# A graph layer with attention and experts: W1 applied before the aggregation, and context from projected value rows

## The edit

The product of xn and W1 is taken first, by token tiles, as rows z, and split into halves `zz`; then (A+I) z is the input of the relu, in 12 blocks. Four of the blocks stand in the query loop, four behind it, four in the first tiles of the W2 layer. The natural halves of xn (`xn`) are gone, on ScalarE and on GpSimd. The values are projected as rows (`vn`), beside the counting of edges, and the context is the product of key weights and value rows, by head pairs of 128 columns. The division of the keys by their sum moves to the context; b2 is folded into the value bias, so GpSimd no longer adds it to X. Buffers and the order of weight loads follow. The norm of x is done in groups of 2, 3 and 5 tiles instead of 5 and 5.

```diff
-        LN_GROUPS = (range(0, 5), range(5, T))
+        LN_GROUPS = (range(0, 2), range(2, 5), range(5, T))
@@ gpsimd
-            for t in range(T):
-                pool.wait_ge(xnh_ok, t + 1)
-                pool.tensor_tensor(xn[1][:, t, :], xnf[:, t, :], xn[0][:, t, :], ALU.subtract).then_inc(xnl_ok, 1)
-            for t in range(T):
-                pool.tensor_tensor(X[:, t, 0:D], X[:, t, 0:D], bc[:, R_B2:R_B2 + D], ALU.add).then_inc(xb_ok, 1)
@@ tensor
+            def z_rows(t):
+                pe.wait_ge(tr_free, t + 1)
+                if t >= 3:
+                    pe.wait_ge(z_free, t - 2)
+                for k in range(K4):
...
+                    mm = three(ps[:, 5 + t % 3, :], [xt[h][:, k, t * P:(t + 1) * P] for h in range(2)],
+                               [wg1[:, h, k, :] for h in range(2)], k == 0, k == K4 - 1)
+                mm.then_inc(z_done, 1)
...
+            for t in range(1, T):
+                if t + 3 < T:
+                    turn_x(t + 3)
+                z_rows(t)
...
+            for t in range(T):
+                v_rows(t)
+                count_group(q)
...
-            def keys_xn(m, ts):
-                for t in ts:
-                    mm = three(ps[:, PB + m, :], [xn[s][:, t, m * P:(m + 1) * P] for s in range(2)],
-                               [e_nat[s][:, t, :] for s in range(2)], t == 0, t == T - 1)
-                return mm
...
+            def agg(i):
+                m, n0, n = AGG[i]
+                pe.wait_ge(a_free, i - 1) if i >= 2 else pe.wait_ge(at_ok, T)
...
+                for a in range(T):
+                    for s in range(2):
+                        mm = pe.matmul(o, zz[:, a, s, m * P:(m + 1) * P], at[:, a, n0:n0 + n],
+                                       start=(a == 0 and s == 0), stop=(a == T - 1 and s == 1))
+                mm.then_inc(a_done, 1)
...
+            q_rows(0)
...
             for p in range(K4):
-                for k in range(K4):
-                    mm = three(ps[:, PB, p * P:(p + 1) * P], [gt[s][:, k, p * P:(p + 1) * P] for s in range(2)],
-                               [wt[:, WV, s, k, p * P:(p + 1) * P] for s in range(2)], k == 0, k == K4 - 1)
+                for t in range(T):
+                    mm = three(ps[:, PB, p * P:(p + 1) * P], [e_nat[s][:, t, p * P:(p + 1) * P] for s in range(2)],
+                               [vn[s][:, t, p * P:(p + 1) * P] for s in range(2)], t == 0, t == T - 1)
...
+            q_rows(1)
...
-            pe.wait_ge(w_lo, 8)
-            with pe.Fori(0, K4) as m:
-                for c, (n0, n) in enumerate(CH):
-                    pe.wait_ge(pj_free, FREE0 + J_1 + NCH * m + c - 1)
-                    for k in range(K4):
-                        mm = three(ps[:, PB + 1 + c, 0:n], [wt[:, WG1, s, k, bass.ds(m * P, P)] for s in range(2)],
-                                   [xt[s][:, k, n0:n0 + n] for s in range(2)], k == 0, k == K4 - 1)
-                    mm.then_inc(pj_done, 1)
...
+            for t in range(2, T):
+                q_rows(t)
+                turn_q(t - 2)
+                if t % 2:
+                    agg(a)
+                    a += 1
+            turn_q(T - 2)
+            agg(a)
+            turn_q(T - 1)
+            for a in range(a + 1, 2 * K4):
+                agg(a)
...
             for g in range(T // 2):
                 for t in range(2 * g, 2 * g + 2):
                     rows_2(t)
+                    if g < 2:
+                        agg(2 * K4 + t)
@@ scalar
+            for t in range(2, T):
+                q_turned(t - 2)
+                q_exps(t)
+                if i < W_G2:
...
+                    w_part(i)
+                    i += 1
+                if t % 2:
+                    a_relu(a)
+                    a += 1
@@ vector
+            def z_low(t):
+                dve.wait_ge(z_hi, t + 1)
+                dve.scalar_tensor_tensor(zz[:, t, 1, :], ps[:, 5 + t % 3, :], ZS / WS, zz[:, t, 0, :],
+                                         ALU.mult, ALU.subtract).then_inc(z_free, 1)
...
+            for t in range(2, T):
+                q_first(t)
+                if t == 2:
+                    identities(range(T))
+                q_turned(t - 2)
+                if i < W_G2:
+                    w_part(i)
+                    i += 1
+                q_second(t)
+                if t % 2:
+                    a_low(a)
+                    a += 1
```

More of the change, by code:

```diff
@@ L51 @@
 HS = 0.125
-KS = 4096.0
+KS = 1024.0
+ZS = 4.0
 EPS = 1e-5
@@ L100, in build @@
         token_rows = nc.dram_tensor("token_rows", (NPAD, ROW), F32, kind="Internal").ap()
-        AT_W, E_W, KF_W, XT_W = ATW * T // 2, T * D, 2 * NPAD, K4 * NPAD
-        one = sb("one", [P, AT_W + E_W + KF_W + XT_W])
+        AT_W, E_W, KF_W, XT_W, W_W = ATW * T // 2, T * D, 2 * NPAD, K4 * NPAD, K4 * D
+        O_G1, O_WK, O_KF = 0, W_W, 2 * W_W
+        O_KEYS = O_KF + KF_W
+        O_OHB = O_KEYS + 2 * SPAN
+        O_OHK = O_OHB + GCH * P
+        O_WV = O_OHK + 1024
+        O_WQ = O_WV + W_W
+        O_XT = O_WQ + W_W
+        EX_W = NE * 2048
+        O_G2 = EX_W
+        assert O_G2 >= O_XT and O_G2 + W_W == O_XT + XT_W and GCH * KEYS <= 1024
+        zone = sb("zone", [P, O_XT + XT_W])
+        one = sb("one", [P, AT_W + E_W])
         two = sb("two", [P, 2 * XT_W])
@@ L115, in build, with weight @@
         e_nat = halves(one, AT_W, E_W, "p (t n) -> p t n", t=T)
[L116 to L122, removed]
+        qt = halves(one, AT_W, E_W, "p (k n) -> p k n", k=K4)
+        kf = zone[:, O_KF:O_KF + KF_W].rearrange("p (r n) -> p r n", r=2)
+        ctxf = zone[:, O_KF + K4 * D:O_KF + K4 * D + D].rearrange("p (k n) -> p k n", k=K4)
+        keys = zone[:, O_KEYS:O_OHB].bitcast(F16).rearrange("p (s n j) -> p s n j", s=2, j=2)
+        ohb = zone[:, O_OHB:O_OHK].bitcast(F16).rearrange("p (c n) -> p c n", c=2 * GCH)
+        ohk = zone[:, O_OHK:O_OHK + GCH * KEYS].bitcast(F16).rearrange("p (c n) -> p c n", c=2 * GCH)
+        xt = halves(zone, O_XT, XT_W, "p (k n) -> p k n", k=K4)
+        ffw = zone[:, 0:EX_W].bitcast(F16).rearrange("p (e s n) -> p e s n", e=NE, s=4)
+        ffh = zone[:, 0:EX_W].bitcast(F16).rearrange("p (e s n) -> p e s n", e=2 * NE, s=2)
+        def weight(start):
+            return zone[:, start:start + W_W].bitcast(F16).rearrange("p (s k n) -> p s k n", s=2, k=K4)
+        wg1, wk_, wv_, wq_, wg2 = (weight(o) for o in (O_G1, O_WK, O_WV, O_WQ, O_G2))
+        b2b = one[:, 0:NE * D]
+        tail = one[:, NE * D:NE * D + 2048]
         xft = [halves(tail, s * 512, 512, "p (k n) -> p k n", k=K4) for s in range(2)]
@@ L143, in build @@
         b1s = sb("b1s", [P, K4])
-        qf = sb("qf", [P, 2, D])
-        QR = 4
-        qs = [qf[:, s, :] for s in range(2)] + [kf[:, 0, s * D:(s + 1) * D] for s in range(2)]
+        QR = 3
+        qf = sb("qf", [P, QR, D])
+        qs = [qf[:, s, :] for s in range(QR)]
+        rf = bc[:, R_BV:R_BV + 2 * D].rearrange("p (s n) -> p s n", s=2)
         YR = 4
@@ L170, in build @@
         vpe, sd, rstd, nwt = (sm(T) for _ in range(4))
-        scr = one
+        scr = one[:, AT_W:AT_W + E_W]
         etab = scr[:, 0:ECF].bitcast(I32).rearrange("p (g n) -> p g n", g=RP)
@@ L183, in build @@
         flag = sm(1, I32)
-        gen = qf.rearrange("p s n -> p (s n)")
+        gen = two[:, 0:6 * ECF]
         ge_i = gen[:, 0:2 * ECF].bitcast(I32).rearrange("p (s n) -> p s n", s=2)
@@ L267, in _, with load @@
         def _(sp):
+            def load(i):
+                if i >= 2:
+                    sp.wait_ge(w_lo, i - 1)
+                sp.dma_start(staged(i), LOADS[i][0]).then_inc(w_in[i % 2], 16)
             for s, (a, b) in enumerate(XG):
                 sp.dma_start(X[:, a:b, 0:D], x[a * P:b * P, :].rearrange("(t p) n -> p t n", p=P)).then_inc(x_in[s], 16)
+                if s < 2:
+                    load(s)
             sp.wait_ge(pad_zero, 1)
             sp.dma_start(X[0:LAST, T - 1, 0:D], x[(T - 1) * P:N, :]).then_inc(x_in[2], 16)
[L272 to L286, removed]
+            for i in range(2, W_ALL):
+                load(i)
+            sp.wait_ge(a_done, KB)
             sp.dma_start(b2b, b2f.partition_broadcast(P)).then_inc(b2f_in, 16)
@@ L416, in _, with v_rows, q_rows, turn_q @@
                             turn_e(m - 1, 2)
-            def q_rows(t, s):
-                pe.wait_ge(pj_free, FREE0 + J_Q + t - 1)
-                for k in range(K4):
[L422 to L426, removed]
+            def v_rows(t):
+                if t < 3:
+                    pe.wait_ge(kp_free, KB + t - 2)
+                else:
+                    pe.wait_ge(v_free, t - 2)
+                for k in range(K4):
+                    mm = three(ps[:, 5 + (T + KB + t) % 3, :], [xt[h][:, k, t * P:(t + 1) * P] for h in range(2)],
+                               [wv_[:, h, k, :] for h in range(2)], k == 0, k == K4 - 1)
+                mm.then_inc(v_done, 1)
+            pe.wait_ge(w_lo, W_V + 2)
+            q = KB - 1
```

(216 more changed lines are left out.)

526 lines of the change are left out of this document (211 added, 315 removed).

## The computation

```python
xn = layernorm(x)
# graph branch: A[d, s] = number of edges s -> d
g = relu((xn + A @ xn) @ W1 + b1) @ W2 + b2
# linear attention, by heads
q = softmax(xn @ Wq.T + bq, over the 64 of a head) * 64 ** -0.5
k = softmax(xn @ Wk.T + bk, over the tokens)
v = xn @ Wv.T + bv
mix = q @ (k.T @ v)              # per head
x = x + g + mix
# one expert of eight per token
xf = layernorm(x); s = softmax(xf @ Wg + bg); e = argmax(s)
out = x + max(s) * (relu(xf @ w1[e] + b1f[e]) @ w2[e] + b2f[e])
```

## Baseline

| what | us |
|---|---|
| median of 3 runs (lowest, highest) | 367.07 (366.71, 368.54) |
| the profiled execution, its span | 366.85, 365.1 |
| TensorE matmuls busy | 288.1 (79%) |
| VectorE, ScalarE, GpSimd busy | 240.7, 173.2, 74.0 |
| mean granted clock of TensorE | 0.911 |
| all 240 matmuls of (A+I) xn | 42.4 |
| one weight half: ScalarE, VectorE (means) | 1.05, 1.22 |

### Its profile

One profiled execution on the slowest core, in us unless ns is written; L12 is line 12 of the kernel. 1 busy time (PEld: TensorE's weight loads), 2 busy tenths in 40 slices (PEclk: granted clock), 3 DMA queues, 4 the chain that ended last, 5 costly groups with the idle time before them and its releaser, 6 DMA issues.

```text
span 365.1 us, 6532 instructions
## 1 busy us (share of the span) xinstructions
PE 288.1 (79%) x2159; PEld 179.3 (49%) x2159; DVE 240.7 (66%) x470; ACT 173.2 (47%) x418; POOL 74.0 (20%) x72
## 2 busy tenths in 40 slices
PE   0405779998888979989999999698995219999991
PEld 0404346665444435555555554264564117777760
DVE  2999977778877637544543266457777714888882
ACT  1434654779888832223432377722111215666630
POOL 0075890001222210000000000000000043466542
PEclk9965598999999989999999999899998556999998
DMA  7430403000000003001543045566111034244510
GB/s 274 164 119 1 117 0 81 36 0 2 0 4 0 0 0 117 0 2 57 161 129 112 2 118 171 168 236 230 57 59 57 4 78 124 79 135 143 169 58 0
DMA packets 17306, 29.79 MB, mean 82 GB/s; under 512 B 3627, under 2 KB 8107, under 8 KB 17152
## 3 DMA queue, kind: packets, MB, share of 16 engines
q1 hardware_dynamic: 13232, 20.93, 17.8%
q0 software_dynamic: 2800, 7.31, 6.6%
q10 hardware_dynamic: 1248, 1.21, 1.1%
HBM read 24.24 MB, written 7.09 MB: 86 GB/s over the span
## 4 chain that ended last, share of the span: by engine, by line
PE 51%; DVE 24%; ACT 11%; DMA 6%; issue 4%; POOL 1%; DVEq 1%; ACTq 0%; SPq 0%; POOLq 0%
PE ps L508 12%; PE ps L348 10%; PE ps L350 10%; PE ps L349 10%; DMA stage<-w 3%; ACT qf L718 3%; ACT one L718 3%; PE ps L598 2%; PE ps L386 2%; DVE small L886 2%; DVE small L870 2%; DMA X<-x 2%; DVE one L1102 2%; DVE small L988 2%; DVE one L1150 2%
## 5 line engine op out<-in xcount | busy, mean ns | idle before, releaser
L325 POOL DMA_INDIRECT two<-token_rows,small x17 | 17.3, 1019 | 171.8 <-DVE small L1245 162.0
L508 PE MATMUL ps<-one,two 128*128 128x420 f16 (+1 forms) x240 | 42.4, 340 | 0.8 <-DVE one L1085 0.8
L348 PE MATMUL ps<-one 128*128 128x128 f16 (+1 forms) x170 | 36.9, 256 | 1.2 <-DVE one L1259 0.8
L349 PE MATMUL ps<-one 128*128 128x128 f16 (+1 forms) x170 | 37.7, 255 | 0.0
L350 PE MATMUL ps<-one 128*128 128x128 f16 (+1 forms) x170 | 37.6, 255 | 0.0
L348 PE MATMUL ps<-one,wt 128*128 128x420 f16 (+1 forms) x96 | 34.2, 356 | 2.7 <-DVE one L901 2.6
L349 PE MATMUL ps<-one,wt 128*128 128x420 f16 (+1 forms) x96 | 34.0, 354 | 0.0
L350 PE MATMUL ps<-one,wt 128*128 128x420 f16 (+1 forms) x96 | 33.9, 353 | 0.0
L508 PEld LDWEIGHTS ps<-one,two 128*128 x240 | 23.5, 98 | 19.6 <-issue 1.0
L358 PE MATMUL ps<-cst,two 128*128 128x128 f32 x40 | 9.4, 412 | 25.5 <-DVE two L895 19.7
L1102 DVE SCALAR_TENSOR_TENSOR one<-stage,one 128x1024 f16<-128x1024 f32 (+1 forms) x16 | 19.5, 1225 | 12.5 <-ACT one L770 12.5
(11 more groups left out here) (190 smaller groups left out, 734.6 us busy)
## 6 DMA issues: line engine op xcount, KB each, us to landing
stage<-w SPq DMA_DIRECT2D x16, 512.0 KB, 4.0
token_rows<-X SPq DMA_DIRECT2D x5, 512.0 KB, 3.8
stage<-g SPq DMA_DIRECT2D x4, 512.0 KB, 3.7
wt<-b2f SPq DMA_DIRECT2D x1, 2048.0 KB, 10.1
X<-x SPq DMA_DIRECT2D x1, 1024.0 KB
stage<-wk SPq DMA_DIRECT2D x2, 512.0 KB, 9.9
stage<-wq SPq DMA_DIRECT2D x2, 512.0 KB, 4.1
stage<-wv SPq DMA_DIRECT2D x2, 512.0 KB, 3.7
```

What stands on the lines that cost most here:

```text
L325: pool.indirect_dma_start(out=rb[:, j, :], out_offset=None, in_=token_rows, in_offset=bass.IndirectOffsetOnAxis(ap=token_i[:, j:j + 1], ax ...
L348: pe.matmul(o, lhs[0], rhs[0], start=start, stop=False)
L349: pe.matmul(o, lhs[0], rhs[1], start=False, stop=False)
L508: mm = pe.matmul(o, xn[s][:, a, bass.ds(m * P, P)], at[:, a, n0:n0 + n], start=(a == 0 and s == 0), stop=(a == T - 1 and s == 1))
```

## Expected

TensorE was taken to bound the kernel's middle, with idle time ahead of the keys. Summed stages ended the output layer at 267 us instead of 284.4; the expert part's unchanged 81 us gave 348 us, range 337 to 359.

## Measured

Faster: a run takes 4.2% less time than it did.

The kernel after takes 351.48 us (median of 4 runs, 350.54 to 353.63) against 366.99 us (366.71 to 368.54) before. The ratio is 0.9576, interval 0.9545 to 0.9606. The profiled execution took 350.54 us, its span is 348.7 us. A span lies about 1.8 us under the device time of its execution, as before the change (365.1 and 366.85).

What follows compares the result with a forecast made beforehand.

Steps and rivals of the forecast that it cites:

- TensorE's work would hardly change and only filled idle time would count: Whole kernel: little TensorE work saved; gain is z filling idle time before the keys, TensorE busy 10.5 of 28.0 us there.
- the 120 matmuls of z: Start, ahead of the keys: z = xn W1 as 120 matmuls of 512 columns, about 24 us.
- The stages: Stage-by-stage estimate of ends: keys near 88 us, value rows 127, context 140, query loop 188, aggregation 203, output layer 267.
- start of the keys: Key projection: z delays its start from 40 to about 50 us, but it then starts with a warm TensorE.
- context and two query tiles: Behind the value rows: end near 140 us; the context is 120 narrow matmuls, about 7 us.
- loop and aggregation: Eight query tiles, some 48 us, end at 188; the next four aggregation blocks, 3.6 us each, end at 203.
- output layer: Before the experts: 52.3 us plus four blocks, a little hidden by waits, about 64 us, ending at 267 instead of 284.4.
- The slower outcome that was named: z waits on VectorE, keys start near 60 us, query loop costs 8 us a tile: 371 us; chance of slower 0.07.
- the length of the value rows with the counting: Behind the keys: value rows are 120 matmuls, about 24 us; with the counting they end near 127 us, keys near 88.
- The forecast cut of 6.6 us: Key stage: shorter, running from about 50 to near 88 us, where before it began at 40 and ended at 84.9.
- the keys would be relieved of GpSimd: Key projection: runs without GpSimd beside it and with a warm TensorE, ending near 88 us instead of 84.9.
- the query loop would run in a lockstep of VectorE and ScalarE: Query loop: a weight half inside the lockstep for six tiles makes a pair 12 to 13 us, against TensorE's 9.5.

## Afterwards

### Why the prediction was right

The main cause: the gain was made ahead of the keys. There TensorE idled 29.8 us before the change and idles 13.2 us now, and z, which replaces the 24.9 us of the W1 layer, delays the keys by only 8.4 us. With z moved behind the keys the kernel took 362.2 us instead of 351.5; with ten subtractions of GpSimd put back at the start, 360.9 us; with both, 370.75 us, 1 per cent slower than the kernel before. In that last run the keys begin 3.5 us later than before the change and the kernel takes 3.7 us longer, so all that comes behind comes out even, with z there in place of the W1 layer: 325.2 us from the start of the keys to the end, 324.8 before the change. In the kernel after the key stage is 4.8 us shorter, and the value rows, the new context, the mixed loop and the output layer cost 4.7 us more than what they replace.

Point by point:

- That TensorE's work would hardly change and only filled idle time would count: right. It is busy 288.1 us before and 287.6 us after. The terms were off, though: the 120 matmuls of z, put at about 24 us, took 25.9 us where they stood alone, and the key stage, which holds the same key matmuls before and after, kept TensorE busy for 33.9 us instead of 37.3.
- The stages, forecast and measured as ends on the span: start of the keys 50 and 48.7 us; end of the keys 88 and 84.0; end of the value rows 127 and 129.1; context and two query tiles 140 and 141.2; loop and aggregation 203 and 206.8; output layer 267 and 267.8.
- The slower outcome that was named needed keys that start near 60 us and 8 us a tile in the query loop; they start at 48.7 us, and a tile takes about 6.6 us.
- The step that failed is the length of the value rows with the counting: forecast 39 us (127 less 88), measured 45.1. That leaves little over TensorE's work there, which is 36.2 us; in the other 8.9 us TensorE waits, 7.6 of them for the one-hot rows that VectorE makes. VectorE, busy for 36.5 us, has value halves, key halves and weight halves between the one-hot rows, and at the end a weight half stands between two counts as in the query loop, 4.6 us a turn. That is read from the trace; no run changed it.
- This miss of 6.1 us, and one of 2.6 us in the query loop with the aggregation blocks behind it (63 us forecast, 65.6 measured), were covered by others the other way: the keys were forecast at 38 us and took 35.3, the output layer at 64 us and took 61.0, the keys began 1.3 us before their forecast start, and the context with its two query tiles took 0.9 us less. The stages added up to 348 us where the span is 348.7, partly by luck.
- The forecast read the keys as ending at 84.9 us before the change. One query tile lies in that; their own matmuls end at 80.4 us, so the stage took 40.1 us and not 44.6. The forecast cut of 6.6 us was 2.1 us on the right footing, and 4.8 us were measured.
- That the keys would be relieved of GpSimd: right, and worth more than the forecast had. With GpSimd's additions of b2 put back beside the keys the kernel took 355.65 us, 4.4 us longer, and the time from the first key maximum to the second grew from 9.1 to 12.6 us; in the kernel before it was 12.15.
- That the query loop would run in a lockstep of VectorE and ScalarE, each waiting for the other, with the weight half inside, 12 to 13 us a pair of tiles instead of TensorE's 9.5: right in mechanism, and close in size at 13.3 us. With the weight half's low part moved behind the next tile's first instructions, and nothing else, the kernel took 343.9 us and a pair of tiles 11.0.
- That GpSimd's subtractions held VectorE up at the start was read from the trace, 6.33 us at one tiny instruction, but no term of the sum had it. With ten subtractions back at the start the kernel took 9.2 us longer, which shows why it mattered: z's first low half came 6.6 us late and the keys began 8.7 us late. z waits for VectorE, so its place at the start is worth little with VectorE held.
- The forecast was given as device time, but the sum was made on spans, which lie about 1.8 us lower. With that the sum says 350, against 351.48 measured.

What stays open: about 1.8 us of the 4.8 us by which the key stage shrank. In the kernel before, TensorE waits 2.64 us ahead of the keys, and their first ten matmuls begin 0.35 us apart instead of 0.18, at a granted clock of 0.50; that is 1.7 us. With z behind the keys the stage took 36.9 us, 1.6 us more than in the kernel after, which fits; no run changed that alone. The new grouping of the norm was not tried alone either; with it in place and z and the subtractions taken back, the keys began later than before the change, so it does not carry the gain.

### What to carry to other kernels

Work that can be done early is worth its length only if it lies where the bottleneck engine idles and if the engines that feed it there have room; here both were needed: z out of the idle time cost 9.8 us, VectorE held by subtractions on GpSimd 9.2, and both together 19.4. When an instruction of a few elements takes microseconds in a trace, look at what the other engines do beside it before calling it a latency. And work that waits for a transfer or another engine, such as a weight half, should not stand in an in-order queue between two steps of a dependent loop: here moving VectorE's part of it by one tile made the kernel 8.1 us shorter (6.1 between the two traces).

### What the hardware showed

Where VectorE was held at the start over a whole run of GpSimd instructions, the hold began beside GpSimd's gather of the edges. With subtractions at the start an instruction of VectorE begun at 24.73 us, during the gather (24.30 to 25.48 us), ended at 31.89 us, over six back-to-back subtractions of about 1.0 us. In the kernel before, a 128x5 product begun at 20.49 us, during the gather (19.91 to 21.09 us), took 6.33 us, over five. In the kernel after, where two fills of 0.5 us follow the gather, a row of xn begun during it took 2.03 us instead of 0.54. The Trainium skill, "SBUF — State Buffer", section "Who interferes with whom", says of VectorE's two-port modes that whichever of VectorE and GpSimd issues first has the shared port pair for the whole instruction and that the other is fully blocked, not throttled. The trace agrees that it is a block, but the longest lasted over the end of the gather and six instructions more.

Away from the gather VectorE took its turn. Beside four more subtractions, two rows of xn took 2.44 us together, about 1.2 us each instead of 0.54. With the additions put back next to the keys the 128x880 one-hot instructions took 1.59 us on average instead of the 0.6 they take alone, some 1.0 us longer. So it is not subtraction against addition; whether the gather makes the difference was not tried.

Behind some of its waits TensorE began at half rate. With z behind the keys, TensorE waited 3.07 us ahead of the keys, and the matmuls of 420 columns there begin in this order in the timeline:

```profile
35.74 0.53 PE L364 MATMUL ps<-zone 128*128 128x420 f16 x1 [3.07 <-DVE zone L941]
...
38.16 0.56 PE L365 MATMUL ps<-zone 128*128 128x420 f16 x1
38.52 0.56 PE L366 MATMUL ps<-zone 128*128 128x420 f16 x1
38.87 0.41 PE L364 MATMUL ps<-zone 128*128 128x420 f16 x1
39.11 0.34 PE L365 MATMUL ps<-zone 128*128 128x420 f16 x1
39.28 0.34 PE L366 MATMUL ps<-zone 128*128 128x420 f16 x1
```

The first nine begin 0.35 us apart (420 columns at 1.2 GHz) and the later ones 0.176 (2.4 GHz), while the granted clock from 35.74 to 38.87 us reads 1.00. In the kernel before, the same beginning of the keys reads 0.50. So a granted clock of 1.00 in a row did not mean that the matmuls ran at the full rate; the times between their starts showed the rate. The nine cost some 1.5 us more, about the 1.6 us that this key stage took more than in the kernel after.
